# Four-bit feed-forward stages of a fused two-layer model on one core: VectorE's stream rounding interleaved anew, gate products moved on TensorE, the residual sum through TensorE and ScalarE

## Chip, core and metric

The kernel runs on one NeuronCore of a Trainium2 chip. It is one program of eight stages, one after the other, over 32 samples. The metric is the device time of one execution in microseconds; smaller is better. Engines are written PE (TensorE, with PEld for its weight loads), DVE (VectorE), ACT (ScalarE), POOL (GpSimd) and SP (SyncE, which issues the DMAs here).

## The reference

x has 32 samples of 256 rows by 128 columns. Eight residual blocks follow each other, each on the layer norm of x; the second and the fourth are the same four-bit feed-forward block, with the same weights:

```python
def fp4_quant_dequant(x):               # BLOCK = 16
    xb = x.reshape(shape[:-1] + (shape[-1] // BLOCK, BLOCK))
    scale = jnp.max(jnp.abs(xb), axis=-1, keepdims=True) / 6.0
    scale = jnp.maximum(scale, jnp.float32(1e-12))
    xn = xb / scale
    idx = jnp.searchsorted(_MID, jnp.abs(xn))
    q = _GRID[idx] * jnp.sign(xn) * scale
def fp4_linear(x, w):
    return jnp.einsum('bsk,nk->bsn', fp4_quant_dequant(x), fp4_quant_dequant(w))
gate = fp4_linear(x, w_gate)            # 128 -> 352
y = fp4_linear(x, w_up)                 # 128 -> 352
h = jax.nn.silu(gate) * y
return fp4_linear(h, w_down)            # 352 -> 128
...
x = x + _L0_attn_a_ref(_layernorm(x), ...)
x = x + _L0_ffn_ref(_layernorm(x), L0_ffn_w_gate, L0_ffn_w_up, L0_ffn_w_down)
x = x + _L0_attn_b_ref(_layernorm(x), ...)
x = x + _L0_ffn_ref(_layernorm(x), L0_ffn_w_gate, L0_ffn_w_up, L0_ffn_w_down)
...
```

Both the normalised x (blocks of 16 along the 128 columns) and the gated h (blocks along the 352) are rounded to the grid of four-bit numbers on the chip. The other stages are spiking attention, window attention, a long convolution (hyena), two ternary feed-forward blocks and grouped attention.

## The kernel before

x stays in SBUF as `core.x`, 128 partitions by 32 samples by two halves by 128 columns, f32. Each stage is one block in which every engine runs its own list of instructions, ordered by the text of the program; semaphores alone tie the lists together. The four-bit stage is `fp4_ffn` (L767). Its first call runs from about 352 to 653 us of the span, its second from about 920 to 1233; the second gets `scratch`, through which SP sends each finished pair of samples out and back in another layout (L809, L813), while the stage goes on.

The unit of work is a pair of samples, k = 0 to 15. x of a pair is 512 columns wide (two samples, two halves). h is handled sample by sample, u = 0 and 1, as 704 columns (two halves of 352). The work of pair k:

- ACT normalises x (`norm`, L888), DVE rounds it (`quantise`, L726, on the x stream), PE turns it (`turn_x`, L937), ACT copies it out of PSUM (`copy_x`, L894).
- PE makes gate and up of a sample in banks 1 to 4 (`gate_up`, L945; there is one set of these banks), ACT takes the Silu of gate (`gate_silu`, L899), DVE multiplies it with up (`gate_times_up`, L824). The banks are free once that product has raised `gated`.
- DVE rounds h, PE turns it in bank 5 and 6 (`turn_h`, L954; one set), ACT copies it (`copy_h`, L904), PE multiplies it by the down weights into bank 7 (`down`, L964), DVE adds the bank to x (`finish`, L830) and takes the statistics for the next layer norm (`take_stats`, L147).

Rounding a stream takes nine operations: the maximum of each block of 16, the grid step (L738), its inverse (L739), the inverse times `NUDGE` (L740), the division (L749), on ACT the Copy by `SHRINK` and the Abs (`shrink`, L882), and on DVE the rounding up (L754), the rounding back (L757) and the product by the grid step (L762). An operation that reads what the one ahead of it on DVE wrote waits on a semaphore of the chain (`Chain`, L42) for it to land. `quantise` runs x of pair k+1 and h of sample 0 of pair k through these operations side by side, then h of sample 1 alone, with `finish(k - 1)` ahead of its rounding.

The lists of one step k (L847, L910, L973) are: DVE product (k, 0); x and h0 side by side, with product (k, 1) ahead of h0's rounding; h1. ACT shrink x, Silu (k, 1), shrink h0, copy x, copy h (k, 0), shrink h1, norm, Silu (k+1, 0), copy h (k, 1). PE gate_up (k, 1), down (k-1, 1), turn x, turn h (k, 0), gate_up (k+1, 0), down (k, 0), turn h (k, 1). In the first call `pipelined` (L499) runs steps 1 to 13 as a loop of the hardware, with counts of semaphores in registers; in the second DVE's list is written out, while ACT and PE keep the loop.

## Time and profile before

| | us |
|---|---|
| three runs | 2133.69, 2135.11, 2140.33 |
| median | 2135.11 |
| profiled execution, its own time | 2138.15 |
| its span, first to last instruction | 2136.3 |
| PE busy in the span | 1718.8 (80%) |
| DVE busy | 1481.6 (69%) |
| ACT busy | 1059.9 (50%) |
| mean granted clock of PE | 0.904 |

Busy shares of a whole program of eight stages say little; each stage has its own bound. A row of the timeline gives the start, the length, the engine, the line, what is written and read, and in brackets how long the engine stood idle and what released it.
### The profile page before, as it was taken

To read this page: it belongs to the slowest core of one execution; us is meant where nothing else is said; L and a number is where in the kernel's file an instruction comes from. 1 tells how busy PE (TensorE), PEld (TensorE's weight loads), DVE (VectorE), ACT (ScalarE), POOL (GpSimd) and SP (SyncE) were. 2 spreads that over 40 slices of the span, in tenths; PEclk is the share of its full clock that TensorE was granted. 3 is DMA by queue.
4 is the path that set the end of the run, shared out by engine and by line. 5 is a ranking of instruction groups with operands and counts; after the bars stand their busy time and mean duration, and the time that the engine had idled before them with its cause. 6 is when DMAs were issued, how large, how long until landed. Compare 5 with 4: busy or idle time off the path is not lost. (4 is left out here: it accounts for less than half of the span.)

```text
span 2136.3 us, 44672 instructions
## 1 busy us (share of the span) xinstructions
PE 1718.8 (80%) x17073; PEld 1178.9 (55%) x17073; DVE 1481.6 (69%) x3124; ACT 1059.9 (50%) x1831; POOL 163.3 (8%) x247
## 2 busy tenths in 40 slices
PE   3899996666666888856666589987987999999798
PEld 2444443544543566635555445545764777777566
DVE  7455554899994888858999833456671778787755
ACT  1788885455544233135555310123762555555387
POOL 2000000000001323300000011351000000000000
PEclk9999997788887899968888789998995999999999
DMA  5000000000000000000000120292000000000011
GB/s 200 2 2 2 2 2 1 0 0 0 0 0 1 1 1 1 1 0 30 30 30 29 35 74 0 83 383 98 0 0 1 3 3 3 3 3 3 2 30 49
DMA packets 60210, 59.12 MB, mean 28 GB/s; under 512 B 1936, under 2 KB 59536, under 8 KB 59664
## 3 DMA queue, kind: packets, MB, share of 16 engines
q1 hardware_dynamic: 60048, 56.82, 7.8%
q8 instruction: 119, 1.95, 0.4%
q14 instruction: 43, 0.35, 0.1%
HBM read 48.03 MB, written 8.78 MB: 27 GB/s over the span
## 5 line engine op out<-in xcount | busy, mean ns | idle before, releaser
L634 ACT ACTIVATE spike_w<-banks 128x1024 f32<-128x1024 f32 x256 | 244.6, 1025 | 44.3 <-PE banks L669 43.3
L942 PE MATMUL banks<-weights,fp_xq 128*128 128x128 f32 x128 | 35.7, 434 | 188.6 <-DVE fp_xq L762 188.6
L1787 ACT ACTIVATE gqa_pr<-banks 128x768 f32<-128x768 f32 x128 | 104.3, 815 | 82.3 <-PE banks L1916 82.2
L683 PE MATMUL banks<-spike_w,spike_vp 128*32 128x256 f32 x2048 | 137.9, 387 | 3.1 <-ACT spike_w L634 1.4
L950 PE MATMUL banks<-wguT,fp_xqT 128*128 128x352 f32 x256 | 127.7, 589 | 7.2 <-DVEq L828 3.8
L1707 DVE TENSOR_REDUCE gqa_nmx<-banks 128x2 f32<-128x256 f32 x128 | 54.1, 423 | 112.7 <-PE banks L1905 109.9
L942 PEld LDWEIGHTS banks<-weights,fp_xq 128*128 128x128 f32 x128 | 22.9, 217 | 196.3 <-DVE fp_xq L762 196.3
L1346 PE MATMUL banks<-taps_w,hyena_xnT 128*128 128x384 f32 x384 | 130.3, 490 | 0.0
L1537 DVE SCALAR_TENSOR_TENSOR ternary_hl<-banks,ternary_hr 128x512 fp32r<-128x512 f32 x128 | 86.1, 691 | 63.2 <-ACT ternary_hr L1576 63.1
L1721 DVE RECIPROCAL gqa_total<-gqa_total 128x128 f32<-128x128 f32 x128 | 119.9, 941 | 1.8 <-ACT gqa_total L1793 1.8
L151 DVE BATCH_NORM_STATS2 st<-x 128x6 f32<-128x128 f32 (+1 forms) x512 | 109.8, 278 | 6.8 <-DMA x<-scratch 3.5
L951 PE MATMUL banks<-wguT,fp_xqT 128*128 128x352 f32 x256 | 114.1, 532 | 0.0
L969 PEld LDWEIGHTS banks<-wdT,fp_hqT 128*128 128x128 f32 (+1 forms) x768 | 100.3, 200 | 20.3 <-ACT fp_hqT L908 4.9
L969 PE MATMUL banks<-wdT,fp_hqT 128*128 128x128 f32 (+1 forms) x768 | 101.7, 284 | 6.1 <-DVE x L834 4.2
L961 PE MATMUL banks<-weights,fp_hq 128*128 128x128 f32 (+1 forms) x384 | 76.3, 354 | 25.3 <-DVE fp_hq L762 25.1
L1346 PEld LDWEIGHTS banks<-taps_w,hyena_xnT 128*128 128x128 f32 x384 | 71.2, 192 | 43.4 <-issue 1.1
L1576 ACT ACTIVATE ternary_hr<-banks 128x512 fp32r<-128x512 f32 x128 | 76.8, 600 | 34.7 <-PE banks L1616 29.0
L1311 DVE TENSOR_TENSOR hyena_g<-banks,proj_bias 128x768 f32 (+1 forms) x32 | 30.6, 958 | 87.1 <-PE banks L1346 87.1
L1708 DVE TENSOR_REDUCE gqa_nmx<-banks 128x2 f32<-128x512 f32 x128 | 87.1, 681 | 0.0
L1054 DVE TENSOR_TENSOR window_prod<-window_qk 128x768 f32<-128x768 f32 x64 | 75.6, 1222 | 14.3 <-ACT window_v L1130 14.3
L1911 PE MATMUL banks<-gqa_q,gqa_kv 32*128 32x256 f32 x512 | 84.3, 403 | 0.0
L897 ACT ACTIVATE fp_xqT<-banks 128x512 f32<-128x512 f32 x32 | 19.1, 598 | 130.9 <-PE banks L942 130.9
(263 smaller groups left out, 4394.9 us busy)
## 6 DMA issues: line engine op xcount, KB each, us to landing
hyena_toep<-filters SPq DMA_DIRECT2D x64, 512.0 KB, 7.9
x<-in_x SPq DMA_DIRECT2D x4, 1024.0 KB, 14.7
scratch<-x SPq DMA_DIRECT2D x16, 256.0 KB, 2.1
x<-scratch SPq DMA_DIRECT2D x16, 256.0 KB, 2.8
out<-x SPq DMA_DIRECT2D x16, 256.0 KB, 2.3
raw_weights<-in_wr SPq DMA_DIRECT2D x1, 2400.0 KB, 17.5
weights<-in_wf SPq DMA_DIRECT2D x1, 1351.5 KB, 7.8
raw_weights<-in_wr SPq DMA_DIRECT2D x1, 1187.5 KB, 12.8
```

Of the source, the lines that this page charges most:

```text
L151: dve.bn_stats(self.st[:, k * 2 + u, half, :], self.x[:, k * 2 + u, half, :])
L634: act.activation(w[:, u % RING, 2 * half:2 * half + 2, :, :].rearrange("p g m n -> p (g m n)"), banks_of(u, half).rearrange("p a n -> p (a ...
L683: last = pe.matmul(outs[32 * g:32 * g + 32, :], vp[:, s % 2, mh, UNITS * g + j, :], w[:, u % RING, g, mh, :], start=(j == 0 and mh == 0), ...
L950: pe.matmul(gate[:, half, :], xT_half, core.wguT[:, 0:FFN], start=True, stop=True)
L951: last = pe.matmul(up[:, half, :], xT_half, core.wguT[:, FFN:2 * FFN], start=True, stop=True)
L969: last = pe.matmul(y[u][:, half * C:(half + 1) * C], hqT[0:n, u, t, half * P:(half + 1) * P], core.wdT[0:n, t, :], start=(t == 0), stop=(t ...
L1346: last = pe.matmul(ps[:, 2 + 2 * u + half, 0:3 * C], xnT[:, u, a:a + P], core.taps_w[:, t, :], start=(t == 0), stop=(t == 2))
L1537: dve.scalar_tensor_tensor(out=hl[:, f, :], in0=hidden[f], scalar=0.0, in1=hr[:, f, :].bitcast(F32), op0=ALU.max, op1=ALU.subtract).then_i ...
L1708: dve.tensor_reduce(nmx[:, n % 2, 1, heads], X2[:, :, P:ROW], AX, ALU.max, negate=True).then_inc(maxed, 1)
L1721: last = dve.reciprocal(total[:, n % 2, cols], total[:, n % 2, cols])
L1787: act.activation(pr[:, n % 2, u], Y2, ACT.Exp).then_inc(expd, 1)
L1911: pe.matmul(Y[i][:, 0:L], kv[r, n_p % KV, 0:P], q[r, n_p % KV, t_p, :], start=False, stop=False, skip_group_check=True)
```

## The change

`fp4_ffn` is written anew; nothing else is touched. All lists are written out for both calls, without a loop. The functions on DVE are cut up so that every operation is placed by itself. The inverse is no longer multiplied by `NUDGE`; the division takes that factor as its scalar. On DVE, product (k, 1) follows the two divisions, and from there x's and h0's rounding are interleaved with the operations of h1. On PE, `turn_h(k-1, 1)` stands ahead of `gate_up(k, 1)`, both `down` of pair k-1 follow that, and `turn_h(k, 0)` stands last in the step. On ACT, Silu (k, 1) stands ahead of x's shrink, and the copies of h come one place later. `finish` is gone: PE first multiplies x of the pair by the identity into bank 7 and adds the down products to it, and ACT copies the bank over x (`residual`). The waits for `added` and the statistics follow that.

```diff
             def gate_times_up(k, u):
-                dve.wait_ge(silu[u], done(k + 1))
-                chain_h.link(dve, dve.tensor_tensor(h[:, u].rearrange("p b i -> p (b i)").rearrange(
-                    "p (h f) -> p h f", h=2), sg[:, u], up, ALU.mult))
-                dve.sem_inc(gated[u], 1)
-
...
+                reach(dve, silu, 2 * k + u + 1)
+                dve.tensor_tensor(h[:, u].rearrange("p b i -> p (b i)").rearrange("p (h f) -> p h f", h=2), sg[:, u],
+                                  up, ALU.mult).then_inc(gated, 1)
+
...
+            def divide(stream, mark):
+                t, inv = stream[0], stream[4]
+                chain.wait(dve, mark)
+                dve.scalar_tensor_tensor(out=t, in0=t, scalar=NUDGE, in1=inv[:, :, None].broadcast_to(t.shape),
+                                         op0=ALU.mult, op1=ALU.mult).then_inc(t_ok, 1)
...
+            for k in range(n_k):
+                more = k + 1 < n_k
                 gate_times_up(k, 0)
-                dve.wait_ge(hT_ps[0], done(k))
-                if left:
-                    dve.wait_ge(normed, done(k + 2))
-                    dve.wait_ge(xT_ps, done(k + 1))
...
-                    last[0].then_inc(quantised, 1)
-                    last[1].then_inc(h_ready[0], 1)
...
+                if more:
+                    reach(dve, normed, k + 2)
+                    x_at = block_maxima(x_stream)
+                reach(dve, gated, 2 * k + 1)
+                h_at = block_maxima(h_stream[0])
+                if more:
+                    x_at = grid_steps(x_stream, x_at)
+                h_at = grid_steps(h_stream[0], h_at)
+                if more:
+                    x_at = inverses(x_stream, x_at)
+                h_at = inverses(h_stream[0], h_at)
+                if more:
+                    divide(x_stream, x_at)
+                divide(h_stream[0], h_at)
+                gate_times_up(k, 1)
+                if more:
+                    x_at = round_up(x_stream, nth_x(k + 1))
+                reach(dve, gated, 2 * k + 2)
+                h_at = block_maxima(h_stream[1])
+                if more:
+                    x_at = round_back(x_stream, x_at)
+                h_at = grid_steps(h_stream[1], h_at)
+                if more:
+                    send_x(k + 1, x_at)
+                h_at = inverses(h_stream[1], h_at)
+                first_at = round_up(h_stream[0], nth_h(k, 0))
+                divide(h_stream[1], h_at)
+                send_h(k, 0, round_back(h_stream[0], first_at))
+                h_at = round_up(h_stream[1], nth_h(k, 1))
+                if k:
+                    stats(k - 1)
+                send_h(k, 1, round_back(h_stream[1], h_at))
+            stats(n_k - 1)
...
-            def step(k, first, left):
-                if left:
-                    shrink(3 * k + 2, xn[:, :, :, :], xa[:, :, :, :], xu[:, :, :, :])
-                gate_silu(k, 1)
-                shrink(3 * k + (3 if left else 2), h[:, 0], ha[:, 0], hu[:, 0])
-                if left:
-                    copy_x(k + 1)
-                copy_h(k, 0)
-                shrink(3 * k + (4 if left else 3), h[:, 1], ha[:, 1], hu[:, 1])
-                if left > 1:
-                    norm(k + 2)
-                if left:
-                    gate_silu(k + 1, 0)
-                copy_h(k, 1)
+                act.activation(hqT[0:96, u, 2, :], hT[0:96, 1, 0:L], ACT.Copy).then_inc(hT_sb, 1)
+
+            def residual(k):
+                reach(act, y_ps, 2 * k + 2)
+                act.activation(core.x[:, 2 * k:2 * k + 2, :, :], y_bank.rearrange("p (u h c) -> p u h c", u=2, h=2),
+                               ACT.Copy).then_inc(added, 1)
 
...
-            pipelined(act, n_k, step)
+            for k in range(n_k):
+                more = k + 1 < n_k
+                if k:
+                    copy_h(k - 1, 1)
+                gate_silu(k, 1)
+                if more:
+                    shrink(x_stream, nth_x(k + 1))
+                shrink(h_stream[0], nth_h(k, 0))
+                if k:
+                    residual(k - 1)
+                if more:
+                    copy_x(k + 1)
+                shrink(h_stream[1], nth_h(k, 1))
+                if k + 2 < n_k:
+                    norm(k + 2)
+                if more:
+                    gate_silu(k + 1, 0)
+                copy_h(k, 0)
+            copy_h(n_k - 1, 1)
+            residual(n_k - 1)
 
...
             def down(k, u):
-                pe.wait_ge(hT_sb[u], done(k + 1))
-                pe.wait_ge(added, done(k))
+                reach(pe, hT_sb, 2 * k + u + 1)
+                if u == 0:
+                    reach(pe, added, k)
+                    pe.matmul(y_bank, ident, core.x[:, 2 * k:2 * k + 2, :, :].rearrange("p u h c -> p (u h c)"),
+                              start=True, stop=False, skip_group_check=True)
                 for half in range(2):
                     for t, (f0, n) in enumerate(FFN_TILES):
                         last = pe.matmul(y[u][:, half * C:(half + 1) * C], hqT[0:n, u, t, half * P:(half + 1) * P],
-                                         core.wdT[0:n, t, :], start=(t == 0), stop=(t == 2))
-                last.then_inc(y_ps[u], 1)
-
...
+                                         core.wdT[0:n, t, :], start=False, stop=(t == 2), skip_group_check=True)
+                last.then_inc(y_ps, 1)
...
-            pipelined(pe, n_k, step)
+            for k in range(n_k):
+                more = k + 1 < n_k
+                if k:
+                    turn_h(k - 1, 1)
+                gate_up(k, 1)
+                if k:
+                    down(k - 1, 0)
+                    down(k - 1, 1)
+                if more:
+                    turn_x(k + 1)
+                    gate_up(k + 1, 0)
+                turn_h(k, 0)
+            turn_h(n_k - 1, 1)
+            down(n_k - 1, 0)
             down(n_k - 1, 1)
```

On DVE, from the divisions of x and h0 on. `fp_xn` is x normalised, `fp_h` is h, `fp_xa`, `fp_xu`, `fp_ha`, `fp_hu` are what ACT's shrink writes, `fp_xq` and `fp_hq` the rounded values. Before:

```order
L749 TENSOR_TENSOR fp_xn<-fp_xn,fp_x_inv 128x512
L749 TENSOR_TENSOR fp_h<-fp_h,fp_h_inv 128x704
L754 SCALAR_TENSOR_TENSOR fp_xn<-fp_xa,fp_xu 128x512
L826 TENSOR_TENSOR fp_h<-fp_sg,banks 128x704
L754 SCALAR_TENSOR_TENSOR fp_h<-fp_ha,fp_hu 128x704
L757 SCALAR_TENSOR_TENSOR fp_xn<-fp_xa,fp_xn 128x512
L757 SCALAR_TENSOR_TENSOR fp_h<-fp_ha,fp_h 128x704
L762 SCALAR_TENSOR_TENSOR fp_xq<-fp_xn,fp_x_max 128x512
L762 SCALAR_TENSOR_TENSOR fp_hq<-fp_h,fp_h_max 128x704
L742 TENSOR_REDUCE fp_h_max<-fp_h 128x44
L738 TENSOR_SCALAR fp_h_max<-fp_h_max 128x44
L739 RECIPROCAL fp_h_inv<-fp_h_max 128x44
```

and now:

```order
L844 SCALAR_TENSOR_TENSOR fp_xn<-fp_xn,fp_x_inv 128x512
L844 SCALAR_TENSOR_TENSOR fp_h<-fp_h,fp_h_inv 128x704
L826 TENSOR_TENSOR fp_h<-fp_sg,banks 128x704
L850 SCALAR_TENSOR_TENSOR fp_xn<-fp_xa,fp_xu 128x512
L830 TENSOR_REDUCE fp_h_max<-fp_h 128x44
L855 SCALAR_TENSOR_TENSOR fp_xn<-fp_xa,fp_xn 128x512
L835 TENSOR_SCALAR fp_h_max<-fp_h_max 128x44
L861 SCALAR_TENSOR_TENSOR fp_xq<-fp_xn,fp_x_max 128x512
L839 RECIPROCAL fp_h_inv<-fp_h_max 128x44
L850 SCALAR_TENSOR_TENSOR fp_h<-fp_ha,fp_hu 128x704
L844 SCALAR_TENSOR_TENSOR fp_h<-fp_h,fp_h_inv 128x704
L855 SCALAR_TENSOR_TENSOR fp_h<-fp_ha,fp_h 128x704
```

The product of sample 1 stands one place further forward, and h1's small operations, which stood one behind the other, have x's and h0's between them.

On PE, from gate and up of sample 1 on (L950 gate, L951 up, L969 down, L942 x turned, L961 h turned). Before:

```order
L950 MATMUL banks<-wguT,fp_xqT 128x352
L951 MATMUL banks<-wguT,fp_xqT 128x352
L950 MATMUL banks<-wguT,fp_xqT 128x352
L951 MATMUL banks<-wguT,fp_xqT 128x352
L969 MATMUL banks<-wdT,fp_hqT 128x128 x6
L942 MATMUL banks<-weights,fp_xq 128x128 x4
L961 MATMUL banks<-weights,fp_hq 128x128 x2
L961 MATMUL banks<-weights,fp_hq 96x128
L961 MATMUL banks<-weights,fp_hq 128x128 x2
L961 MATMUL banks<-weights,fp_hq 96x128
L950 MATMUL banks<-wguT,fp_xqT 128x352
```

and now, from the turning of sample 1 of the pair before on (L1016 h turned, L1005 gate, L1006 up, L1023 x by the identity, L1027 down, L997 x turned):

```order
L1016 MATMUL banks<-weights,fp_hq 128x128 x2
L1016 MATMUL banks<-weights,fp_hq 96x128
L1016 MATMUL banks<-weights,fp_hq 128x128 x2
L1016 MATMUL banks<-weights,fp_hq 96x128
L1005 MATMUL banks<-wguT,fp_xqT 128x352
L1006 MATMUL banks<-wguT,fp_xqT 128x352
L1005 MATMUL banks<-wguT,fp_xqT 128x352
L1006 MATMUL banks<-wguT,fp_xqT 128x352
L1023 MATMUL banks<-x,weights 128x512
L1027 MATMUL banks<-wdT,fp_hqT 128x128 x12
L997 MATMUL banks<-weights,fp_xq 128x128 x4
L1005 MATMUL banks<-wguT,fp_xqT 128x352
```

Both samples' down products stand between the two gate_up, the turning of h0 behind the second.

On ACT, one step from h's copy to the next shrink of h0 (L902 is the Silu, L885 and L886 the shrink, L897 the copy of x). Before:

```order
L885 ACTIVATE fp_xu<-fp_xn 128x512
L886 ACTIVATE fp_xa<-fp_xn 128x512
L902 ACTIVATE fp_sg<-banks 128x704
L885 ACTIVATE fp_hu<-fp_h 128x704
L886 ACTIVATE fp_ha<-fp_h 128x704
L897 ACTIVATE fp_xqT<-banks 128x512
```

and now (L949 Silu, L932 and L933 shrink, L959 the copy over x, L944 the copy of x turned):

```order
L949 ACTIVATE fp_sg<-banks 128x704
L932 ACTIVATE fp_xu<-fp_xn 128x512
L933 ACTIVATE fp_xa<-fp_xn 128x512
L932 ACTIVATE fp_hu<-fp_h 128x704
L933 ACTIVATE fp_ha<-fp_h 128x704
L959 ACTIVATE x<-banks 128x512
L944 ACTIVATE fp_xqT<-banks 128x512
```

The Silu has moved ahead of x's shrink, and the new copy stands ahead of that of x.

## Rows read from the trace of the kernel before

**Rows 1.** The page: granted TensorE clock in 40 slices, 53.4 us each, in tenths.
```profile
PEclk9999997788887899968888789998995999999999
```

**Rows 2.** Busy time in stretches: first gate products of both stages to the last step.
```profile
368.10:639.50 271.40, 179.03 (x818) 134.54 (x819) 244.96 (x460) 135.00 (x250) 0.00 (x0) 0.81 0.00 0
934.60:1205.00 270.40, 180.08 (x823) 135.22 (x823) 243.80 (x453) 135.21 (x249) 0.00 (x0) 0.81 0.09 27
```

**Rows 3.** Timeline, VectorE: start, length in us; first and last step of each stage.
```profile
368.14 0.89 DVE L826 TENSOR_TENSOR fp_h<-fp_sg,banks 128x704 f32<-128x704 f32 x1 [7.74 <-ACT fp_sg L902]
...
640.06 0.88 DVE L826 TENSOR_TENSOR fp_h<-fp_sg,banks 128x704 f32<-128x704 f32 x1
...
934.60 0.89 DVE L826 TENSOR_TENSOR fp_h<-fp_sg,banks 128x704 f32<-128x704 f32 x1 [7.74 <-ACT fp_sg L902]
...
1204.85 0.88 DVE L826 TENSOR_TENSOR fp_h<-fp_sg,banks 128x704 f32<-128x704 f32 x1
```

**Rows 4.** Timeline, VectorE, one step of the second stage; in brackets idle before, releaser.
```profile
1043.42 0.88 DVE L826 TENSOR_TENSOR fp_h<-fp_sg,banks 128x704 f32<-128x704 f32 x1
...
1044.55 0.69 DVE L742 TENSOR_REDUCE fp_x_max<-fp_xn 128x32 f32<-128x512 f32 x1 [0.25 <-DVE fp_h L826]
...
1045.94 0.17 DVE L738 TENSOR_SCALAR fp_x_max<-fp_x_max 128x32 f32<-128x32 f32 x1
...
1046.71 0.12 DVE L740 TENSOR_SCALAR fp_x_inv<-fp_x_inv 128x32 f32<-128x32 f32 x1
...
1047.53 0.88 DVE L749 TENSOR_TENSOR fp_h<-fp_h,fp_h_inv 128x704 f32<-128x704 f32 x1
...
1048.83 0.69 DVE L754 SCALAR_TENSOR_TENSOR fp_xn<-fp_xa,fp_xu 128x512 f32<-128x512 f32 x1 [0.42 <-ACT fp_xa L886]
...
1050.83 0.89 DVE L754 SCALAR_TENSOR_TENSOR fp_h<-fp_ha,fp_hu 128x704 f32<-128x704 f32 x1 [0.47 <-ACT fp_ha L886]
...
1054.45 0.88 DVE L742 TENSOR_REDUCE fp_h_max<-fp_h 128x44 f32<-128x704 f32 x1
...
1056.05 0.19 DVE L740 TENSOR_SCALAR fp_h_inv<-fp_h_inv 128x44 f32<-128x44 f32 x1
...
1056.27 0.89 DVE L749 TENSOR_TENSOR fp_h<-fp_h,fp_h_inv 128x704 f32<-128x704 f32 x1
...
1057.08 0.68 DVE L834 TENSOR_TENSOR x<-x,banks 128x512 f32<-128x512 f32 x1
...
1057.67 0.86 DVE L151 BATCH_NORM_STATS2 st<-x 128x6 f32<-128x128 f32 x4
...
1058.69 0.89 DVE L754 SCALAR_TENSOR_TENSOR fp_h<-fp_ha,fp_hu 128x704 f32<-128x704 f32 x1 [0.16 <-ACT fp_ha L886]
```

**Rows 5.** Timeline, TensorE and ScalarE, the same step of the second stage.
```profile
1043.56 0.88 PE L961 MATMUL banks<-weights,fp_hq 128*128 128x128 f32 x6 [0.34 <-DVE fp_hq L762]
...
1044.50 0.83 PE L950 MATMUL banks<-wguT,fp_xqT 128*128 128x352 f32 x2
...
1046.94 1.50 PE L969 MATMUL banks<-wdT,fp_hqT 128*128 128x128 f32 x12
...
1048.70 0.74 ACT L902 ACTIVATE fp_sg<-banks 128x704 f32<-128x704 f32 x1
...
1053.79 1.11 PE L942 MATMUL banks<-weights,fp_xq 128*128 128x128 f32 x4 [5.34 <-DVE fp_xq L762]
...
1054.93 0.60 ACT L897 ACTIVATE fp_xqT<-banks 128x512 f32<-128x512 f32 x1 [4.13 <-PE banks L942]
...
1055.97 1.38 PE L950 MATMUL banks<-wguT,fp_xqT 128*128 128x352 f32 x2
```

**Rows 6.** Busy time in stretches (PE, PEld, DVE, ACT, POOL), granted clock behind them.
```profile
1050.90:1051.40 0.50, 0.00 (x0) 0.00 (x0) 0.50 (x1) 0.00 (x0) 0.00 (x0) 0.50 0.00 0
...
1071.40:1074.80 3.40, 3.08 (x12) 2.72 (x13) 3.26 (x7) 1.25 (x3) 0.00 (x0) 0.50 0.00 0
...
1074.80:1075.30 0.50, 0.50 (x3) 0.28 (x3) 0.50 (x2) 0.39 (x2) 0.00 (x0) 1.00 0.00 0
```

131 lines of the change are left out of this document (65 added, 66 removed).

## The prediction

> **What bounds the kernel now.** I began with the stages the edit touches. The line of granted clock shows two stretches of slices whose digits swing between 7 and 9, the two four-bit stages [rows 1]. The busy time of each engine says what they are bound by: between the first gate product and the last step VectorE works 90% of both stretches, TensorE 66%, ScalarE 50%, and TensorE's clock averages 0.81 [rows 2]. So VectorE's queue sets the pace, and the measure is one step, a pair of samples, from one product of `gate_times_up(k, 0)` to the next. Fifteen steps take 640.06 - 368.14 = 271.9 us in the first stage and 1204.85 - 934.60 = 270.3 us in the second [rows 3], that is 18.13 and 18.02 us each. The rows of one step of the second stage show both the price of VectorE's work and where it stands idle [rows 4]. Starts that follow at once lie 0.81 us apart for a 704-column operation (1056.27 to 1057.08) and 0.59 to 0.60 for a 512-column one (1057.08 to 1057.67). VectorE idles 0.25 us after the first product, 0.42 before x is rounded (until ScalarE has written `xa`), 0.47 before h0 is rounded and 0.16 before h1 is rounded.
>
> **The change, part by part.** Prices are per step, from rows 4 unless said otherwise.
>
> 1. The product by `NUDGE` (L740) goes into the division, which becomes a three-operand operation. The other three-operand operations of 704 and 512 columns (0.89 and 0.69 us) last as long as the two-operand division (0.88), so the division stays at 0.81 and 0.60 between starts. Three small operations go: 0.22 for h1 (1056.05 to 1056.27), 0.12 for x, about 0.10 for h0. Gain 0.45.
> 2. The sum into x (L834) leaves VectorE: gain 0.60. In its place TensorE multiplies x by the identity into the sum's bank (one 128x512 product, which runs as two passes), and ScalarE copies the bank to x. A 128x352 pass takes about 0.30 us at the high clock (eight from 1044.50 to 1046.94 [rows 5]), so two 512-column passes take about 0.87; no row shows one, and the bounds are 0 (all of it beside VectorE's work) and 0.87 (all of it in the way). I take 0: before x is turned, TensorE stands idle for 5.34 us now [rows 5] and for about 1.0 in the walk below. The copy costs ScalarE 0.60, as L897 does [rows 5]; ScalarE has half of its time free [rows 2]. If that cover is gone, the turning of x and its copy come later by up to 0.87.
> 3. Between each operation and the next of its stream now stands another stream's. h1's maximum, grid step, inverse and division took 1056.27 - 1054.45 = 1.82 us with only each other to wait for. Between them stand x's last two operations and h0's rounding, so they cost 0.81 + 0.11 + 0.29 = 1.21, of which 0.22 is counted in 1. Gain 0.39. Statistics between h1's two roundings save one more landing, 0.11, and h1's rounding has no wait left, 0.16. Against it, h0's last product follows its rounding directly: 0.11 lost.
> 4. `gated` is raised by the product itself, and x's maximum does not wait for the product's landing. Of the 1.13 us from the product to the maximum (1043.42 to 1044.55) 0.81 stays: gain 0.32. After the second product h1's maximum does not wait for ScalarE, and x's rounding has the product ahead of it. The waits of 0.42 and 0.47 and the landing between them become one of about 0.2. Gain about 0.85.
> 5. The loop `Fori` of the first stage is written out. VectorE's list of the second stage was already so, and its steps are 0.1 us shorter. Gain in the first stage alone, about 0.1.
>
> **The walk at the high clock.** In us from the start of product (k, 0). VectorE: x's maximum 0.81, h0's 1.41, grid steps and inverses from 2.22 (0.77 today, 1045.94 to 1046.71), division of x 3.01, of h0 3.61, free for product (k, 1) at 4.42, x rounded from 5.43 (0.2 waited), h1's maximum 6.03, x back 6.84, x sent 7.57, h0 rounded 8.46, h1 divided 9.27, h0 back 10.08, h0 sent 10.99, h1 rounded 11.80, statistics 12.61, h1 back 13.41, h1 sent 14.33, next product at 15.15. The sum agrees: 12 x 0.81 + 5 x 0.60 + 1.19 of small ones + 0.80 of statistics + 0.44 of waits = 15.15. So VectorE alone would gain 2.9 us on today's mean of 18.02 (parts 1 to 4 add up to 2.8; the first step of a stage is longer than the rest).
>
> What product (k, 1) waits for is new. `turn_h(k-1, 1)` now stands directly ahead of `gate_up(k, 1)`, and ScalarE's `copy_h(k-1, 1)` ahead of the Silu. h1 is sent until 0.07, its six transposes run from 0.12 to 1.0 (0.88 us [rows 5]), the eight gate and up passes to 3.4 (2.44), their landing 0.2, the Silu 0.74 [rows 5]: ready at 4.35. VectorE comes at 4.42. The chain fits with **0.07 us to spare, at the high clock only**. Today VectorE comes to that product at 1050.83 - 0.47 - 0.89 = 1049.47, 6.05 us after the first, and the chain has 1.7 us to spare.
>
> **What is late next: TensorE's clock.** In the same walk x is turned from 8.24, gate and up of the next pair run from 9.4 to 11.9, h0 is turned until 12.8, and TensorE then has nothing until 15.27: 2.4 us of idleness directly ahead of that chain. Today its long gap lies elsewhere, and in it the clock falls: the matmuls that begin at 1046.94 end at 1048.44 [rows 5], and from 1050.90 the clock reads 0.50 [rows 6], the lower level of 1.2 GHz. There the fall came 2.5 us after the last matmul. At another fall (1071.40 to 1074.80 [rows 6]) the lower level held 3.4 us while TensorE worked 3.08 of them, and then it rose. At the low level two gate passes last 1.38 us (1055.97) where they last 0.83 at the high one (1044.50) [rows 5]. I therefore take it that the clock falls in or just behind the new gap in most steps, and that 3.4 us of the critical chain run at half speed. They do 1.7 us of work, so the chain ends 1.7 late; 0.07 was spare, which leaves 1.6, and the walk gives 16.8 us. Some steps in a stage escape and take 15.2, and the first ones are longer, as now. I take **16.75 us as the mean step**.
>
> The Trainium skill bears on this step (TensorE: Matmul & The Clock Gate, HAM oscillation): idle gaps between bursts of matmuls throttle the array, and the price is paid at every burst, but its general rule reaches only gaps longer than the 2.4 us of the walk. By that rule alone the clock would stay up, which is rival A. This case's trace has falls 2.5 us into longer gaps [rows 5, 6], which speaks for a fall here without showing one for a gap as short.
>
> **The sum.** First stage 15 x (18.13 - 16.75) = 20.7, second 15 x (18.02 - 16.75) = 19.1. At the end of each stage `down` of the last pair's first sample moves behind the turning of the second, and the identity product and ScalarE's copy stand in the last chain: 1 us lost in each. Together 37.8. The profiled execution took 2138.15 us on the clock of the timed runs (1.85 of it outside the span), so it would take 2100.3. It lies 3.0 above the median of 2135.1; against that median the forecast is **2097 us**.
>
> **Rivals.**
>
> A. The clock stays up, because the gap is too short. Steps of 15.2 us: 15 x (2.93 + 2.82) - 2 = 84 us gained, 2051. For it: the gap is half of today's 5.3. Against it: falls came 2.5 us into a gap, and smaller gaps of 1.0 and 0.7 around the turning of x lie in the same step. If it falls in every other step only, the mean is 16.0 and the time 2075. Chances 0.07 and 0.15.
>
> B. The row durations do not carry over: a pass of the identity product in the way, ScalarE (now with the Silu ahead of x's Copy and Abs) late for x's rounding, or h1's. Each is worth 0.3 to 0.9 us per step, that is 10 to 27 us: 2107 to 2124. Chance 0.12.
>
> C. Slower. The low level holds through the whole step. Then gate, up, both `down` and the identity take twice as long, TensorE has 21 us of work in a step, and with its waits becomes the bound at about 22.5 us. Time 2135 + 30 x 4.4 = 2267. It decides at the point where 5.8 us of the chain run low: half of that, less 0.07, is the 2.85 between 15.15 and 18.0. Against it: the clock rises after 3.4 us of nearly unbroken work now [rows 6], it averages 0.81 in both stages [rows 2], and a slow TensorE has no pauses. With two such stretches in each step the kernel would be where it is. Chances 0.03 for slower, 0.04 for no difference.
>
> D. The change does not do what it says, if a wait orders the streams again, as the one for `gated` ahead of h's maximum. The product is one operation back by then and has landed, so I give it nothing of its own; it is in B.
>
> **The numbers.** Forecast, one fall in most steps, 2085 to 2107: 0.59. The clock up 0.07, up in every other step 0.15, B 0.12, no difference 0.04, slower 0.03. A measurement tells about 0.3% of this kernel, some 6 us, from no change. The range from 2066 to 2118 leaves out the clock that never falls, the far end of B, and C. Faster by more than 0.3% 0.93, within 0.3% 0.04, slower 0.03.
>
> **What the profile after would show.** Right: products (k, 0) 16.5 to 17.1 us apart in both stages; VectorE idle 1 to 2 us ahead of product (k, 1), released by ScalarE's Silu, and about 0.2 ahead of x's rounding; no other wait over 0.15; granted clock 0.5 for 3.4 us per step from about the first product on; the 128x512 product about 0.87 us and before the turning of x. Wrong: steps of 15.2 and a clock of 1.0 throughout (A), waits ahead of x's or h1's rounding (B), a clock below 0.7 in the stages (C).

## The result, and the profile after

The changed kernel took 2061.30 us (median of four runs, 2060.93 to 2061.63) against 2135.82 for the kernel before, measured beside it: a ratio of 0.9649, 95% interval 0.9634 to 0.9665. That is 74.5 us less where 38 were forecast, and 5 us below the lower end of the range. The profiled execution took 2060.93 us, with a span of 2059.1.

The page of the kernel after, granted clock in 40 slices; it answers to [rows 1]:

```profile
PEclk9999999899997999979999899998977999999899
```

Busy time in stretches of the kernel after, from the first product to the last step of each stage; it answers to [rows 2] (length, then PE, PEld, DVE, ACT, POOL, granted clock, DMA share, GB/s):

```profile
367.30:600.00 232.70, 174.13 (x838) 122.14 (x838) 221.01 (x399) 141.71 (x263) 0.00 (x0) 0.93 0.00 1
896.00:1128.00 232.00, 174.37 (x835) 122.29 (x836) 220.54 (x392) 140.82 (x262) 0.00 (x0) 0.92 0.10 32
```

VectorE is now busy for 95% of both stages, and the clock rose from 0.81 to 0.93 and 0.92. Timeline of VectorE in the kernel after, first and last product (k, 0) of each stage, as in [rows 3]:

```profile
367.34 0.89 DVE L826 TENSOR_TENSOR fp_h<-fp_sg,banks 128x704 f32<-128x704 f32 x1 [7.22 <-ACT fp_sg L949]
...
601.93 0.88 DVE L826 TENSOR_TENSOR fp_h<-fp_sg,banks 128x704 f32<-128x704 f32 x1
...
896.06 0.89 DVE L826 TENSOR_TENSOR fp_h<-fp_sg,banks 128x704 f32<-128x704 f32 x1 [7.56 <-ACT fp_sg L949]
...
1129.13 0.88 DVE L826 TENSOR_TENSOR fp_h<-fp_sg,banks 128x704 f32<-128x704 f32 x1
```

Fifteen steps take 234.59 us in the first stage (before: 271.92) and 233.07 in the second (270.25). The mean step is 15.64 and 15.54 us. The two stages gave 74.5 of the 77.2 us between the two profiled executions (2138.15 and 2060.93); the rest lies ahead of, between and behind these stretches.

One late step of the second stage on VectorE, timeline of the kernel after; it answers to [rows 4]:

```profile
1036.94 0.88 DVE L826 TENSOR_TENSOR fp_h<-fp_sg,banks 128x704 f32<-128x704 f32 x1
...
1040.44 0.88 DVE L844 SCALAR_TENSOR_TENSOR fp_h<-fp_h,fp_h_inv 128x704 f32<-128x704 f32 x1
1041.44 0.89 DVE L826 TENSOR_TENSOR fp_h<-fp_sg,banks 128x704 f32<-128x704 f32 x1
1042.47 0.69 DVE L850 SCALAR_TENSOR_TENSOR fp_xn<-fp_xa,fp_xu 128x512 f32<-128x512 f32 x1
...
1052.32 0.88 DVE L826 TENSOR_TENSOR fp_h<-fp_sg,banks 128x704 f32<-128x704 f32 x1
```

Product (k, 1) follows after 4.50 us, in other steps after 4.46, and the next product (k, 0) comes after 15.38. TensorE and ScalarE in the same step, with the start of the next; it answers to [rows 5]:

```profile
1037.40 0.85 PE L1016 MATMUL banks<-weights,fp_hq 128*128 128x128 f32 x6 [1.04 <-ACT fp_hqT L955]
...
1040.45 1.02 PE L1023 MATMUL banks<-x,weights 128*128 128x512 f32 x2
1040.65 0.76 ACT L949 ACTIVATE fp_sg<-banks 128x704 f32<-128x704 f32 x1 [1.50 <-PE banks L1006]
...
1041.31 2.84 PE L1027 MATMUL banks<-wdT,fp_hqT 128*128 128x128 f32 x24
...
1044.18 0.60 ACT L959 ACTIVATE x<-banks 128x512 f32<-128x512 f32 x1 [0.39 <-PE banks L1027]
...
1045.41 0.66 PE L997 MATMUL banks<-weights,fp_xq 128*128 128x128 f32 x4 [1.27 <-DVE fp_xq L861]
...
1046.76 0.86 PE L1005 MATMUL banks<-wguT,fp_xqT 128*128 128x352 f32 x2 [0.69 <-ACT fp_xqT L944]
...
1052.46 0.87 PE L1016 MATMUL banks<-weights,fp_hq 128*128 128x128 f32 x6 [2.42 <-DVE fp_hq L861]
```

VectorE was free for product (k, 1) at about 4.30 us (the division of h0 starts at 1040.44, and the next start could follow 0.80 later); the Silu ended at 1041.41, 4.47 us into the step, and the product began 0.03 later. So the chain through TensorE and ScalarE sets this product even at the high clock, by 0.15 us or so.

The identity product costs 0.86 us between starts and lies under VectorE's work. The gap ahead of `turn_h` is 2.42 us in one step and 1.04 in the next. In the step ahead of the short gap, gate and up of the next pair ran slowly and ended late, because the clock had fallen **behind the turning of x** and not in the gap. The steps where it did fall on the chain came at the start of each stage. Timeline of the kernel after, VectorE, pair 2 and the start of pair 3:

```profile
399.36 0.88 DVE L826 TENSOR_TENSOR fp_h<-fp_sg,banks 128x704 f32<-128x704 f32 x1
...
405.31 0.89 DVE L826 TENSOR_TENSOR fp_h<-fp_sg,banks 128x704 f32<-128x704 f32 x1 [1.57 <-ACT fp_sg L949]
...
416.19 0.88 DVE L826 TENSOR_TENSOR fp_h<-fp_sg,banks 128x704 f32<-128x704 f32 x1
```

That step took 16.83 us, and product (k, 1) waited 1.57. The stretches of lower clock of the first stage, from pair 2 on, in the kernel after; they answer to [rows 6]:

```profile
400.00:403.40 3.40, 3.40 (x9) 2.04 (x8) 3.40 (x9) 0.86 (x2) 0.00 (x0) 0.50 0.00 0
417.10:420.40 3.30, 3.30 (x7) 1.96 (x7) 3.30 (x8) 0.86 (x2) 0.00 (x0) 0.50 0.00 0
427.30:430.70 3.40, 3.13 (x6) 1.88 (x7) 3.29 (x5) 2.83 (x7) 0.00 (x0) 0.50 0.00 0
458.10:461.40 3.30, 3.14 (x6) 1.89 (x7) 3.19 (x5) 2.74 (x7) 0.00 (x0) 0.50 0.00 0
488.80:492.10 3.30, 3.15 (x6) 1.90 (x7) 3.19 (x5) 2.73 (x7) 0.00 (x0) 0.50 0.00 0
```

The first two begin 0.6 and 0.9 us after product (k, 0), on the chain. The third begins 11.1 us after it, and from there one begins in every second step, 9.5 to 9.7 us after the product, until the stage ends. There the next pair's gate and up have time, and nothing waits. In the second stage one fall lies on the chain (929.05, 1.3 us after product (k, 0) of pair 2), and from pair 4 on one comes in every second step, 9.8 to 9.9 us after the product. From pair 4 on the steps of both stages last 15.34 to 15.39 us; in each stage only pairs 1 to 3 waited long at product (k, 1), 0.5 to 1.8 us each.

Over both stages the product line of the kernel after had these waits, against 18.7 us in 6 waits before; of the 27.0 us, 14.8 are the first product of each stage:

```profile
its engine sat idle before it (us, times) until:
  ACT fp_sg L949: 27.0, 12
```

### The profile page after: what moved, and what is told of

Same layout as the page of the kernel before. It is cut to its first block and busy times, and to the rows that moved or that the text cites. A ratio compares the mean times of both kernels' runs of the same rounds, so it can differ in the third digit from the quotient of the medians.

```text
span 2059.1 us, 43641 instructions
## 1 busy us (share of the span) xinstructions
PE 1709.0 (83%) x17137; PEld 1153.3 (56%) x17137; DVE 1432.1 (70%) x2996; ACT 1075.5 (52%) x1863; POOL 162.8 (8%) x247
## 3 DMA queue, kind: packets, MB, share of 16 engines
q8 instruction: 130, 2.13, 0.4%
## 5 line engine op out<-in xcount | busy, mean ns | idle before, releaser
L1005 PE MATMUL banks<-wguT,fp_xqT 128*128 128x352 f32 x256 | 124.1, 573 | 25.9 <-ACT fp_xqT L944 22.0
L1006 PE MATMUL banks<-wguT,fp_xqT 128*128 128x352 f32 x256 | 111.1, 520 | 0.0
L1016 PE MATMUL banks<-weights,fp_hq 128*128 128x128 f32 (+1 forms) x384 | 56.9, 287 | 62.0 <-DVE fp_hq L861 46.3
L1027 PEld LDWEIGHTS banks<-wdT,fp_hqT 128*128 128x128 f32 (+1 forms) x768 | 91.8, 193 | 16.3 <-issue 16.3
L1027 PE MATMUL banks<-wdT,fp_hqT 128*128 128x128 f32 (+1 forms) x768 | 91.7, 276 | 0.0
L949 ACT ACTIVATE fp_sg<-banks 128x704 f32<-128x704 f32 x64 | 48.1, 752 | 81.4 <-PE banks L1006 81.4
L1016 PEld LDWEIGHTS banks<-weights,fp_hq 128*128 128x128 f32 (+1 forms) x384 | 44.7, 142 | 78.8 <-DVE fp_hq L861 71.6
L1005 PEld LDWEIGHTS banks<-wguT,fp_xqT 128*128 128x128 f32 x256 | 52.8, 229 | 58.5 <-ACT fp_xqT L944 30.2
```

The source lines that it names most:

```text
L1005: pe.matmul(gate[:, half, :], xT_half, core.wguT[:, 0:FFN], start=True, stop=True)
L1006: last = pe.matmul(up[:, half, :], xT_half, core.wguT[:, FFN:2 * FFN], start=True, stop=True)
L1016: last = pe.transpose(out[0:n], hflat[:, half * FFN + f0:half * FFN + f0 + n], ident)
L1027: last = pe.matmul(y[u][:, half * C:(half + 1) * C], hqT[0:n, u, t, half * P:(half + 1) * P], core.wdT[0:n, t, :], start=False, stop=(t == ...
```

## The experiments

Each edit is made in the changed kernel, unless said otherwise.

### Is there a price in the gap, and can one step into it?

**fill** puts three 128x352 f32 products into the gap (six passes), whose result nobody reads.

```diff
                 turn_h(k, 0)
+                if more:
+                    for _ in range(3):
+                        pe.matmul(xT[:, 0:FFN], ident, core.wguT[:, 0:FFN], start=True, stop=True)
```

> The changed kernel, with three more f32 products of 128x352 (six passes, 0.30 us each at the high clock, 1.8 us) on TensorE in every step, written to the bank of x turned, behind turn_h(k, 0), where TensorE stood idle for 2.4 us. Nothing reads them. Theory (the chain from the last product of h1 to the Silu has only about 0.1 us to spare, and a fall of the clock onto it costs up to 1.6 us; in the changed kernel that happened in three or four steps of each stage alone): the gap is gone, no fall reaches the chain, every step takes 15.35 to 15.5 us, and the time falls from 2061.3 by 5 to 8 us, to 2053 to 2056. Rival (TensorE's clock does not matter in these stages, and the long first steps are a filling of the pipeline): the same time within 2 us, the first steps stay at 16 to 17 us. Second rival (added work on TensorE is in the way): 15.35 + up to 1.8 per step, 2061 to 2115.

2059.86 us, ratio 0.9657 (0.9641 to 0.9673). The expected gain of 5 to 8 us missed: the interval overlaps that of the changed kernel, and the four runs spread from 2054.59 to 2062.55. In the trace, of the fastest of them, no fall lies on the chain from pair 2 on, and the waits on the product line fell from 27.0 to 23.1 us. Some steps were 0.4 to 0.6 us longer than 15.34: those with a fall behind the turning of x, since the products then run at half speed and end late.

**pad** gives VectorE a product of 300 columns that nobody reads, 0.38 us per step. It does not touch the chain; the gap ahead of `turn_h` grows to 2.80 us.

```diff
+                dve.tensor_tensor(pad[:, :], core.wguT[:, 0:300], core.wguT[:, 0:300], ALU.mult)
                 send_h(k, 1, round_back(h_stream[1], h_at))
```

> The changed kernel, with one more VectorE operation per step (a product of 300 columns into a tile that nothing reads, about 0.35 us) behind the statistics, ahead of h1's rounding back. Theory (where the falls of the clock meet a step depends on the step's length against the distance of the clock's changes; in the changed kernel two steps last 30.69 us, the falls lie 30.72 us apart, and so the falls stay at a harmless place, 9.5 to 11 us into every second step): a step longer by 0.35 us loses that place, falls reach the chain in most steps, steps take 16.5 to 17.1 us as in the prediction, and the time is 2061 + 30 x 1.2 to 1.7, 2097 to 2112. Rival (the falls keep away from the chain by themselves, whatever the step's length): 2061.3 + 32 x 0.35 = 2072.5.

2104.15 us, ratio 0.9859 (0.9843 to 0.9875), 43 us above the changed kernel where the added work is 32 x 0.38 = 12.2. Timeline of pad, VectorE:

```profile
1084.41 0.88 DVE L827 TENSOR_TENSOR fp_h<-fp_sg,banks 128x704 f32<-128x704 f32 x1
...
1090.22 0.89 DVE L827 TENSOR_TENSOR fp_h<-fp_sg,banks 128x704 f32<-128x704 f32 x1 [1.44 <-ACT fp_sg L951]
...
1101.49 0.88 DVE L827 TENSOR_TENSOR fp_h<-fp_sg,banks 128x704 f32<-128x704 f32 x1
...
1107.30 0.89 DVE L827 TENSOR_TENSOR fp_h<-fp_sg,banks 128x704 f32<-128x704 f32 x1 [1.43 <-ACT fp_sg L951]
```

The steps settle at 17.07 us, with 1.43 or 1.44 waited at product (k, 1). Busy time in stretches of pad shows why:

```profile
1084.50:1088.00 3.50, 3.45 (x10) 2.64 (x11) 3.50 (x9) 0.86 (x2) 0.00 (x0) 0.52 0.00 0
1101.00:1101.40 0.40, 0.00 (x0) 0.00 (x0) 0.40 (x1) 0.00 (x0) 0.00 (x0) 1.00 0.00 0
1101.70:1105.00 3.30, 3.30 (x10) 2.53 (x11) 3.30 (x9) 0.86 (x2) 0.00 (x0) 0.51 0.00 0
```

The clock is up in the gap (TensorE does nothing at 1101.00), falls as the product starts, and the first 3.4 us of the chain run at 1.2 GHz, in every step once they have settled. This is the state that the prediction described. The waits on the product line grew by 32.2 us (to 59.2 in 33), and the added work is 12.2 us: 44.4 of the 44.5 us between the profiled executions.

**padfill** is both edits. If the wait in pad is the clock's, the filling takes it away and leaves the work.

> Both: the VectorE operation of 300 columns and the three products in TensorE's gap. Theory: with the gap filled the added VectorE work costs what it lasts, 0.35 us per step, so 11 us over the kernel with the filled gap alone, 2064 to 2068; the difference between this and the run with the VectorE operation alone is the clock's. Rival (the VectorE operation delays something other than the clock): as slow as with the VectorE operation alone.

2067.62 us, ratio 0.9696 (0.968 to 0.9712). The waits are back at 24.6 us and the undisturbed step is 15.72. The lock on the clock cost 2104.15 - 2067.62 = 36.5 us in pad, which is **shown**: six idle passes more, 36.5 us less.

### What is each part of the change worth?

**silu** puts ScalarE's Silu (k, 1) behind x's shrink again, as it stood before.

```diff
-                gate_silu(k, 1)
                 if more:
                     shrink(x_stream, nth_x(k + 1))
+                gate_silu(k, 1)
```

> The changed kernel with one part undone: on ScalarE the Silu (k, 1) stands behind the shrink of x again, as in the kernel before. VectorE's order is kept, so product (k, 1) still comes at 4.4 us. x's Copy and Abs end at about 5.0 us (division of x from 2.95, 0.63, then 1.14, with nothing ahead of them), the Silu at 5.8. Theory: product (k, 1) waits 1.3 us for the Silu and x's rounding waits no longer (0.15), so the step grows by about 1.2 us, 2061 + 32 x 1.2 = 2099, give or take 8 for the clock. Rival (the order on ScalarE is free): 2061, since ScalarE is busy only half of the time.

2088.58 us, ratio 0.9791 (0.9775 to 0.9808): 27 us lost. At the high clock product (k, 1) comes after 5.44 us (1005.67 to 1011.11) and the step is 16.09, 0.75 longer; 1.2 was expected. Over 30 steps that is 22 us, and the steps of both stages together are 23 us longer in the trace, so its falls cost about what they cost in the changed kernel; silu was not run with the gap filled. Timeline of silu, VectorE:

```profile
1011.11 0.89 DVE L826 TENSOR_TENSOR fp_h<-fp_sg,banks 128x704 f32<-128x704 f32 x1 [1.06 <-ACT fp_sg L949]
```

**nudge** undoes part 1: the factor is an operation of its own again, three small ones per step.

```diff
             def divide(stream, mark):
-                dve.scalar_tensor_tensor(out=t, in0=t, scalar=NUDGE, in1=inv[...], op0=ALU.mult, op1=ALU.mult)
+                dve.tensor_tensor(t, t, inv[...], ALU.mult)
...
+                h_at = nudge(h_stream[0], h_at)
```

> The changed kernel with part 1 undone: the inverse is multiplied by the factor in an operation of its own again, for x, h0 and h1, each directly behind the inverse. By the rows this is 0.12 + 0.10 and for h1 about 0.28, with a landing, so 0.5 us per step. Theory (lock of step and clock): a step of 15.85 us at the high clock loses the harmless place of the falls and settles at about 17.07, 2100 to 2106. Rival (parts add up): 2061.3 + 32 x 0.5 = 2077.

2103.45 us, ratio 0.9856 (0.9838 to 0.9874). The undisturbed step is 15.62, only 0.28 more, which over 30 steps is 8.4 us; 42 were lost. The steps settle at 17.05 to 17.07 with a fall 0.2 to 0.5 us after the product.

**nudgefill** is nudge with the gap filled as in fill.

> The changed kernel with part 1 undone (the factor as an operation of its own), and with three products of 128x352 in TensorE's gap. With part 1 undone alone the time was 2103.5, 42 us over the changed kernel, at 17.05 us per step; two steps that escaped the fall took 15.62. Theory (the three small operations cost 0.28 per step themselves, the rest is the clock): 15.62 per step, the time of the kernel with the filled gap, 2060, plus 32 x 0.28: 2065 to 2071. Rival (the small operations cost 1.4 us per step through waits on VectorE): 2100.

2069.60 us, ratio 0.9695 (0.9681 to 0.971). Against fill (2059.86, whose own runs spread over 8 us) part 1 is worth 9.7 us; the rest of nudge's 42 was the clock.

**sumdve** undoes part 2: no identity product, no copy on ScalarE, the sum on VectorE.

```diff
-                pe.matmul(y_bank, ident, core.x[:, 2 * k:2 * k + 2, :, :]..., start=True, stop=False)
...
+                dve.tensor_tensor(both, both, y_bank..., ALU.add).then_inc(added, 1)
```

> The changed kernel with part 2 undone: the sum into x on VectorE again, ahead of h1's rounding, and no product by the identity and no copy over x on the other engines. VectorE's work grows by 0.60, and the statistics wait for the sum's landing, 0.15 in the first stage: 16.0 to 16.1 us at the high clock. Theory (lock): steps near 17.07 in most of both stages, 2098 to 2108. Rival (parts add up): 2061.3 + 32 x 0.7 = 2084. Second rival (TensorE's identity product is in the way in the changed kernel): less than 2084.

2078.37 us, ratio 0.9734 (0.9716 to 0.9751). The undisturbed step is 15.94, 0.59 above 15.35, as forecast for the sum. The expected lock did not come: most falls lie 8 to 10.6 us after the product, and from pair 2 on none begins on the chain, though low stretches of 6.8 us that begin there delay the next product (k, 1) by up to 0.9 us. Without the identity product the gap ahead of the turning of x is 2.13 us, not 1.27; that this moves the falls is likely, but was not tried. Theory missed; the parts add up: 2061.3 + 30 x 0.59 = 2079. The time lies below the 2084 of the second rival as well, but only because the sum costs 0.59 and not 0.7: nothing is left for an identity product in the way.

**beforefill** asks the kernel before: five products ahead of its turning of x, where its gap of 5.34 us is.

```diff
                 if not first:
                     down(k - 1, 1)
+                for _ in range(5):
+                    pe.matmul(xT[:, 0:FFN], ident, core.wguT[:, 0:FFN], start=True, stop=True)
```

> The kernel before, with five products of 128x352 in TensorE's long gap ahead of the turning of x (3.0 us at the high clock; the gap was 5.3). Theory (in the kernel before the chain to the Silu has 1.7 us to spare and nothing else waits for TensorE, so its clock is free there): the granted clock rises in the four-bit stages, the time stays at that of the kernel before within 4 us. Rival (the kernel before loses time to the clock as well, so part of what the change gains was the clock's): faster by 10 us or more.

2138.10 us, ratio 1.0022 (1.0012 to 1.0031). Busy time in stretches of beforefill:

```profile
368.10:639.50 271.40, 215.07 (x974) 147.49 (x975) 245.59 (x461) 135.08 (x249) 0.00 (x0) 0.92 0.00 0
934.60:1204.00 269.40, 212.75 (x972) 146.88 (x972) 242.99 (x452) 135.08 (x249) 0.00 (x0) 0.93 0.09 27
```

The clock rises from 0.81 to 0.92 and 0.93, and fifteen steps still take 271.6 and 270.3 us. In the kernel before the falls cost nothing; its chain had 1.7 us to spare. In beforefill some falls even come 1.1 to 1.9 us after the product, on the chain, and a step with one is at most 0.24 us longer (18.17 against 17.93). The median is 4.6 us above that of the kernel before, which is outside the noise though small; where these 4.6 us lie was not found: the spans of the two profiled executions are equal (2136.0 and 2136.3).

### How little tips it, and does slack cure it?

**pad80** is pad with 80 columns, 0.16 us; **pad600** is pad with 600.

> The changed kernel with a VectorE operation of 80 columns, about 0.15 us, in place of the one of 300. A step takes 15.5 us at the high clock and two of them 31.0, against 30.7 between the falls. Theory (the harmless place is held only while two steps last as long as the falls lie apart): the falls move 0.3 us earlier in the step every second step and reach the chain within a few steps, which then take 16.5 to 17.1: 2085 to 2103. Rival (the lock has room for 0.15 us): 2061 + 32 x 0.15 = 2066.

> The changed kernel, with a VectorE operation of 600 columns (about 0.69 us) in place of the one of 300 (0.38 us). With 300 columns every step settled at 17.07 us, though the high clock alone gives 15.72, with the fall of the clock at the start of product (k, 0). Theory (step and clock lock together: a fall that comes late in the chain makes the step longer and so comes earlier in the next, until the step is 17.07): the second 300 columns only take the place of clock loss, steps stay near 17.07, and the time is within 4 us of the 2104 of the run with 300 columns. Rival (each step pays its work and then a fixed price for the fall, 1.35 us): 2104 + 32 x 0.31 = 2114.

pad80 took 2098.99 us, ratio 0.9835 (0.9819 to 0.9852): 0.16 us of work per step, 5 in all, cost 38. Its undisturbed step is 15.50, and it settles at 17.06 to 17.07, with a fall 0.8 us after the product. pad600 took 2104.28, ratio 0.9859 (0.9842 to 0.9876), the same as pad with half the columns, and within the 4 us that its theory gave. The steps are not what the theory said: they do not stay near 17.07. Runs of undisturbed steps of 16.03 alternate with hit ones of 17.37 down to 17.10, and such a run ends in a step of 18.78. Timeline of pad600, VectorE, and busy time in that step:

```profile
469.30 0.88 DVE L827 TENSOR_TENSOR fp_h<-fp_sg,banks 128x704 f32<-128x704 f32 x1
476.50 0.89 DVE L827 TENSOR_TENSOR fp_h<-fp_sg,banks 128x704 f32<-128x704 f32 x1 [2.83 <-ACT fp_sg L951]
488.08 0.88 DVE L827 TENSOR_TENSOR fp_h<-fp_sg,banks 128x704 f32<-128x704 f32 x1
```

```profile
468.80:475.50 6.70, 6.07 (x15) 4.05 (x16) 4.87 (x10) 0.86 (x2) 0.00 (x0) 0.50 0.01 2
```

That the sum over such a mixture equals that of pad is in part chance, and does not show that the second 300 columns are free in each step.

**fill2** is fill with two products. **again** (the changed kernel once more) and **fill2b** (fill2 once more) were run side by side.

> The changed kernel with two products of 128x352 in TensorE's gap instead of three: 1.2 us at the high clock, 2.4 us at the low one, so that they fit the gap at either. With three, steps that had a fall behind the turning of x were 0.4 to 0.6 us longer (3.5 us of filling at the low clock). Theory: a gap of 1.2 us is still too short for a fall onto the chain, and nothing is in the way: 2052 to 2058. Rival (the gap is long enough for falls again): 2061 or, if the falls lock onto the chain, up to 2100.

> The changed kernel once more, to stand beside the next one on one chip. All theories: 2061 within 2 us.

> The changed kernel with two products in TensorE's gap, once more, beside the changed kernel on one chip. Theory (it spares the falls on the chain in the first steps, 4.4 us in the first stage and 2.9 in the second by the steps of the profile, and nothing else): 3 to 7 us faster than the changed kernel. Rival (the two products only reorder which steps are hit): no difference.

fill2 took 2057.02 us, ratio 0.9631 (0.961 to 0.9651); again 2062.93, 0.9674 (0.9657 to 0.969); fill2b 2055.85, 0.9635 (0.9622 to 0.9648). Two products save 7.1 us beside the same kernel without them (2062.93 to 2055.85), at the upper end of what was expected. Busy time of the first stage in fill2:

```profile
367.40:598.90 231.50, 180.34 (x898) 125.22 (x898) 222.81 (x402) 141.43 (x263) 0.00 (x0) 0.99 0.00 1
```

The clock stays up there from pair 1 on, and the steps are 15.34 as before. In the second stage, and in both stages of fill2b, it still falls in every second step, 10.3 to 10.6 us after the product, and the step behind such a fall is about 0.04 us longer. So the changed kernel leaves the clock only its first steps to take.

**padslack** keeps pad's 300 columns and moves the statistics of pair k-2 ahead of product (k, 1), so that VectorE comes 0.6 us later to it; **slack** is that move without the 300 columns; **slackfill** adds fill2's two products.

```diff
                 divide(h_stream[0], h_at)
+                if k > 1:
+                    stats(k - 2)
                 gate_times_up(k, 1)
...
-                if k:
-                    stats(k - 1)
                 send_h(k, 1, round_back(h_stream[1], h_at))
```

> The changed kernel with the VectorE operation of 300 columns, as in the run that took 2104, and with the statistics of pair k-2 ahead of product (k, 1) in place of those of pair k-1 between h1's roundings. VectorE then comes to product (k, 1) at 5.3 us, not 4.5, and the chain has 0.8 to 0.9 us to spare; h1's roundings keep the added operation between them. Theory (the price of a fall is 1.35 to 1.7 less what the chain has to spare): a fall costs 0.5 to 0.8, steps take 15.6 without and at most 16.4 with one, 2070 to 2086. Rival (the fall costs the same wherever the statistics stand, since other waits on TensorE take over): 2104.

> The changed kernel with the statistics of pair k-2 ahead of product (k, 1), in place of those of pair k-1 between h1's roundings, and nothing added. By the rows of the run with 0.38 us of added work a step takes 15.31 - 0.38 + 0.11 for h1's landing, now uncovered, 15.0 at the high clock. Two steps are then shorter than the 30.7 us between falls, so the falls wander, and reach the chain in some steps at a price of 0.9 to 1.1, the spare 0.6 taken off. Theory: a mean of 15.3 to 16.0, 2053 to 2078. Rival (the moved statistics are a gain of their own and falls stay away): 15.0 throughout, 2045 to 2051.

> The same, with two products of 128x352 in TensorE's gap. Theory: no fall reaches the chain, 15.0 per step, 0.35 below the 15.35 of the changed kernel with the filled gap alone (2056): 2042 to 2048, the fastest of all. Rival (15.31 was set by TensorE or ScalarE, not by VectorE's list): 2053 to 2056.

padslack took 2060.19 us, ratio 0.9651 (0.9633 to 0.9669), 10 us below its expected range and 44 us below pad. Timeline of padslack, VectorE:

```profile
1036.38 0.87 DVE L151 BATCH_NORM_STATS2 st<-x 128x6 f32<-128x128 f32 x4
1037.16 0.87 DVE L827 TENSOR_TENSOR fp_h<-fp_sg,banks 128x704 f32<-128x704 f32 x1
1038.01 0.69 DVE L851 SCALAR_TENSOR_TENSOR fp_xn<-fp_xa,fp_xu 128x512 f32<-128x512 f32 x1
```

The statistics fill the time in which VectorE had waited for ScalarE: 0.16 us ahead of product (k, 1) and 0.2 ahead of x's rounding. The undisturbed step is 15.31 us, not pad's 15.73, and the falls stay where they cost nothing. So the move does two things at once: it gives the chain slack, and it brings the step back to the length of the changed kernel's, where the falls kept a harmless place without slack. Which of the two saved the 44 us padslack does not show. Steps that were hit still took 16.51 to 16.64, 1.2 to 1.3 over the others, where 0.5 to 0.8 was expected.

slack took 2055.71, ratio 0.9632 (0.9616 to 0.9647), and slackfill 2049.34, ratio 0.9601 (0.9588 to 0.9614), with most steps at 15.05 to 15.3 us. slack lies in its expected range, and falls reach its chain again (two in the late second stage, steps of 16.20 and 16.62 us). slackfill is the fastest of all, 12 us below the changed kernel, but 1 us above its expected range: the mean step is 15.24 where 15.0 was expected. In its trace no fall lies on the chain from pair 2 on.

## Why the prediction was wrong, and where it was right

**The bound and the walk held.** VectorE sets the pace. At the high clock the walk gave 15.15 us for a step, the trace 15.34 to 15.39, 0.2 more, spread over the step in pieces of 0.1 and less. Product (k, 1) was forecast at 4.42 us and came at 4.46 to 4.50, but not for the forecast reason: the walk had VectorE come last, 0.07 us behind the chain, and in the trace VectorE is free at about 4.30 and waits for the Silu. x's rounding was forecast at 5.43 and measured at 5.53, x sent at 7.57 and 7.72. The gap ahead of the chain was forecast at 2.4 us and is 2.42.

**The parts.** Part 1 (0.45 us per step) was too large: 0.28 in the undisturbed step, 9.7 us of time. Part 2 held in size (0.60; 0.59 measured, 17 us) and in cover: the identity product is 0.86 us, not in the way. Of part 4 the wait ahead of x's rounding held, 0.22 us (1041.44 to 1042.47, less 0.81) where 0.2 was forecast; the part was not undone. silu undoes another piece, the Silu's place ahead of x's shrink, on which the chain depends: 27 us. Parts 3 and 5 were not tried alone.

**The step that failed** is "What is late next: TensorE's clock", in the words "the clock falls in or just behind the new gap in most steps" and the mean step of 16.75 us drawn from them. The mechanism is there, and its price too: with a fall on the chain the steps of the first stage take 16.83 and 16.95, 1.5 to 1.6 over the others. What was wrong is **how often**: two steps of the first stage and one of the second, not most of them. After those the falls move to the far side of the step, where they are harmless. The row that the prediction leaned on, a fall 2.5 us behind the last matmul, was one of the early ones: of 28 falls in the kernel before, in gaps of 5.3 to 5.7 us, six lie within 2.6 us of the last matmul, the others up to 5.2 behind it. 15 x (16.75 - 15.64) + 15 x (16.75 - 15.54) = 34.8 us; that and the 2 us allowed for the ends of the stages, which did not show, make up the miss of about 36.

**Why it is not in most steps.** I had asked whether the clock falls near the gap, but not where it falls in the *next* step. When falls hit in successive steps, their distance in these traces is 17.06 to 17.07 us (399.99 and 417.05 in the kernel after), whatever the step. A fall keeps its place only if the step that is hit lasts as long. In a shorter one it comes later in each following step, in a longer one earlier. The traces of six kernels, undisturbed steps and hit steps of the first stage, in us:

| kernel | undisturbed | with a fall on the chain | what follows |
|---|---|---|---|
| after | 15.35 | 16.83, 16.95 | leaves the chain |
| silu | 16.09 | 16.31, 16.53, 16.79 | leaves it, comes back |
| pad80 | 15.50 | 16.93 rising to 17.07 | stays |
| nudge | 15.62 | 17.05 | stays |
| pad | 15.73 | 17.15 falling to 17.07 | stays |
| pad600 | 16.03 | 17.36 falling to 17.11 | leaves it after a step of 18.78, comes back |

Busy time in stretches of silu, its first stage, shows the drift:

```profile
399.30:402.70 3.40, 3.03 (x9) 2.31 (x10) 3.40 (x9) 0.86 (x2) 0.00 (x0) 0.50 0.00 0
416.40:419.70 3.30, 3.30 (x10) 2.25 (x9) 3.30 (x9) 1.10 (x3) 0.00 (x0) 0.50 0.00 0
433.50:436.80 3.30, 3.30 (x6) 2.06 (x7) 3.26 (x8) 1.60 (x4) 0.00 (x0) 0.50 0.00 0
443.70:447.00 3.30, 3.30 (x6) 2.04 (x7) 3.19 (x6) 2.88 (x6) 0.00 (x0) 0.50 0.01 2
```

The products (k, 0) stand at 399.54, 415.85 and 432.38: the first three falls come 0.2 us ahead of one, then 0.5 and 1.0 behind, and the fourth is behind the turning of x. The changed kernel's hit steps take 15.35 + 1.6 = 16.95 at most and miss 17.06 by a tenth; pad80, with 0.16 us more, reaches it, since its hit steps grow as the fall comes later: 16.93 with a fall 0.28 us after the product, 16.95 at 0.56, 17.07 at 0.79.

The last part of the way out is a jump. In the nine traces of the changed kernel and its variants with a fall on the chain from pair 2 on (after, again, silu, nudge, pad80, pad, pad600, padslack, slack) every fall from 0.32 us ahead of product (k, 0) to 0.80 us after it is followed by one 17.07 us later, and every fall 0.84 to 1.52 us after it by one 10.24 us later, behind the turning of x of the same step. In the kernel after that is the fall at 417.05, 0.86 us after the product, with the next at 427.29; pad80 settles just short of it, at 0.80. Why the distance changes there is not shown. In the second stage pad80, nudge and pad lose a fall in this way, 0.95 to 1.30 us after the product, before they lock from pair 7, 6 and 5 on.

This reading fits all six; that the hit step's length decides was not tried by itself. Nor does length alone bring a fall onto the chain: sumdve, at 15.94, has none there. Afterwards the changed kernel keeps another rhythm: falls 30.72 us apart (427.29, 458.01, 488.73) beside two steps of 15.35.

The Trainium skill (TensorE: Matmul & The Clock Gate, HAM oscillation) tells of a loop whose idle gaps throttle the array once in every turn, so that each burst pays for it. pad agrees, with a gap of 2.80 us, a fall on the chain in each settled step and 1.4 us waited; the changed kernel does not, with most falls where nothing waits.

**The rivals.** A gave 2051, 10 us under the measured time. Its steps of 15.2 are near the 15.34 to 15.39 of most steps, and from pair 4 on the clock stays up through the gap of 2.42 us; but it does not stay up throughout, it falls in every second step behind the turning of x. Its second form had that rhythm, but put these falls on the chain (2075). B, x's rounding late or the identity product in the way, was not seen. C did not occur; the longest steps of the kernel after are 16.95 us, and even in pad600, where the low level at times held over the whole chain, such a step took 18.78, not 22.5.

## What to carry to other kernels

Where a chain over several engines has no slack at TensorE's high clock and an idle gap ahead of it, walk several steps, not one, and ask where the next fall lands: here 0.16 us of added work per step decided between falls that cost nothing and one on the chain in nearly every step. Products that nobody reads, put into the gap, take the falls off the chain (36.5 us in pad, 7 in the changed kernel); independent work ahead of the chain's consumer fills waits and gives slack (both together 12 us here); where the chain has slack, as in the kernel before, filling the gap gives nothing. And measure a part of a change with the gap filled, for undoing it otherwise may show the clock's jump with it: 42 us for a part that is worth 10.
